# Two transformer layers on eight cores: clearing moved, transfers split by part, last normalisation regrouped

**Profiler page.** The page is one execution under the profiler, slowest core; times in us unless marked ns, Lnnn a source line. Parts: engine busy times, 40 slices in busy tenths (PEclk is TensorE's granted clock), DMA queues, the critical chain, the costliest instruction groups (busy, mean ns, idle before and its releaser), DMA issues.

```text
span 280.7 us, 6295 instructions; the slowest of 8 cores (276.3 to 280.7 us)
## 1 busy us (share of the span) xinstructions
PE 257.7 (92%) x2387; PEld 216.9 (77%) x2387; DVE 189.9 (68%) x474; ACT 157.8 (56%) x309; POOL 62.2 (22%) x70
## 2 busy tenths in 40 slices
PE   6478799999999989999999999989999999999991
PEld 4367678898978879868887876777788777989990
DVE  3388998997877668798999963458887114264224
ACT  2140258472742654768427687992335999992530
POOL 6276551341552332051000020400000003000000
PEclk9889799999999999999999999999999999999998
DMA  4889898000000000045100000131300000000000
GB/s 97 251 225 278 150 289 262 2 2 0 1 2 2 0 2 0 2 154 164 60 2 19 2 21 0 77 116 75 112 4 19 21 2 2 2 0 19 4 0 19
DMA packets 13516, 17.27 MB, mean 62 GB/s; under 512 B 2016, under 2 KB 8560, under 8 KB 13488
## 3 DMA queue, kind: packets, MB, share of 16 engines
q1 hardware_dynamic: 12688, 16.50, 20.5%
q10 hardware_dynamic: 800, 0.39, 0.5%
HBM read 14.00 MB, written 2.36 MB: 58 GB/s over the span
## 4 chain that ended last, share of the span: by engine, by line
PE 73%; DVE 10%; DMA 6%; ACT 4%; issue 3%; SPq 1%; POOL 1%; ACTq 1%; DVEq 0%; POOLq 0%
PE up_bank L1065 13%; PE down_bank L1084 10%; PE value_bank L1084 9%; PE score L1065 6%; PE score L916 5%; PE value_bank L983 4%; DMA wv<-in_L_attn_Wv 3%; PE small L848 3%; PE score L1017 3%; PE score L957 3%; PE value_bank L976 3%; PE score L1031 2%; PE score L903 2%; DVE pm L1276 2%; PE small L840 2%
## 5 line engine op out<-in xcount | busy, mean ns | idle before, releaser
L593 ACT ACTIVATE probs<-score 128x1024 f32<-128x1024 f32 x48 | 47.7, 1023 | 17.8 <-PE score L957 13.7
L1065 PE MATMUL up_bank<-hidT,w 128*128 128x256 f32 x176 | 46.9, 389 | 0.8 <-ACT half_up L568 0.4
L1316 DVE TENSOR_REDUCE most<-score 128x4 f32<-128x1024 f32 x32 | 38.1, 1221 | 5.3 <-PE score L1017 3.8
L715 POOL TENSOR_TENSOR rstd<-ve,half 128x2 f32<-128x2 f32 x12 | 8.6, 720 | 148.6 <-DVE ve L1216 148.5
L568 ACT ACTIVATE half_up<-up_bank,half_b 128x256 f32<-128x256 f32 x64 | 26.9, 474 | 24.4 <-PE up_bank L1065 22.1
L1065 PEld LDWEIGHTS up_bank<-hidT,w 128*128 128x128 f32 x176 | 30.2, 190 | 6.3 <-ACT half_up L568 1.8
L1084 PE MATMUL down_bank<-w,hT 128*128 128x128 f32 x256 | 32.9, 277 | 0.0
L1084 PE MATMUL value_bank<-w,hT 128*128 128x128 f32 x256 | 32.8, 277 | 0.0
L1084 PEld LDWEIGHTS down_bank<-w,hT 128*128 128x128 f32 x256 | 31.1, 192 | 1.5 <-issue 0.2
L1084 PEld LDWEIGHTS value_bank<-w,hT 128*128 128x128 f32 x256 | 30.9, 192 | 1.1
L1395 DVE SCALAR_TENSOR_TENSOR hT<-tanh_up,half_up 128x512 f32<-128x512 f32 x32 | 22.4, 705 | 3.7 <-ACT tanh_up L576 2.9
(11 more groups left out here) (174 smaller groups left out, 415.0 us busy)
## 6 DMA issues: line engine op xcount, KB each, us to landing
w<-in_L_ffn_w SPq DMA_DIRECT2D x2, 1024.0 KB, 11.5
w<-in_L_ffn_We SPq DMA_DIRECT2D x2, 1024.0 KB, 12.0
by_head<-halves SPq DMA_DIRECT2D x4, 512.0 KB, 2.9
ks<-by_head SPq DMA_DIRECT2D x12, 128.0 KB, 2.7
qs<-by_head SPq DMA_DIRECT2D x12, 128.0 KB, 2.7
qs<-mostT SPq DMA_DIRECT2D x4, 128.0 KB, 2.6
rows<-in_rows SPq DMA_DIRECT2D x1, 448.0 KB, 6.4
rows<-in_rows SPq DMA_DIRECT2D x1, 320.0 KB, 9.5
```

Of the source, the lines that this page charges most:

```text
L593: act.activation(probs[:, x % KEPT, :], src[:, :], ACT.Exp, scale=SCALE).then_inc(probs_ready.sem, 1)
L1065: last = pe.matmul(hidden_bank(i)[:, (ft % 2) * L:(ft % 2 + 1) * L], w1[:, layer_of(f), e, ft * P:(ft + 1) * P], hidT[:, f % B, :], start= ...
L1316: v.tensor_reduce(most[:, att % 2, :, PAIR * jp:PAIR * jp + PAIR, g].rearrange("p t e -> p e t"), score_of(("most", m)).rearrange("p (e t ...
```

**Timings so far.**

| what | value |
|---|---|
| time, median of 3 runs | 281.33 us (280.44 to 281.67) |
| profiled execution: its time | 282.46 us |
| its span on the slowest core | 280.7 us (cores: 276.3 to 280.7) |
| TensorE busy (PE) | 257.7 us, 92% |
| VectorE busy (DVE) | 189.9 us, 68% |
| ScalarE busy (ACT) | 157.8 us, 56% |
| GpSimd busy (POOL) | 62.2 us, 22% |
| chain that ended last: PE, DVE, DMA | 73%, 10%, 6% |
| by_head<-halves, 4 transfers | 512 KB each, 2.9 us to landing |
| ks<-by_head and qs<-by_head, 12 each | 128 KB each, 2.7 us to landing |

**Task.**

```python
xn = _layernorm(x)                                   # x: (16, 256, 128), 16 heads of 8
x = x + attn_relative(xn, ...) + ffn0(xn, ...)       # softmax(q k + q pos) v; top 2 of 8 experts, silu
xn = _layernorm(x)
x = x + attn1(xn, ...) + ffn1(xn, ...)
# ffn1:
out1 = _layernorm(x + attn_out, ln1_g, ln1_b)
acc = sum over the top 2 experts of gate * (gelu(out1 @ We1[e] + be1[e]) @ We2[e] + be2[e])
return _layernorm(out1 + acc, ln2_g, ln2_b)          # (x - m) / sqrt(v + eps) * g + b
```

**Patch.** The step place.0 goes from its place ahead of mask.0 to the one behind shift.13 and ahead of root.6, and mask.0 goes ahead of gain_n1.0. The store of halves becomes two, one for each part, each with a semaphore of its own; the four copies of high parts wait for the first, the two of low parts for the second. The last normalisation becomes (sum - mean) * gain, which needs no root, and then one pass of times root plus residual; for the second sequence the first of these goes ahead of add_o.5.

```diff
 "sync":
-        put.2 copies.2 put.3 copies.3 maxima.2 maxima.3 put.4 copies.4 put.5 copies.5 maxima.4 maxima.5 store.0 store.1
+        put_high.2 put_low.2 copies_high.2 copies_low.2 put_high.3 put_low.3 copies_high.3 copies_low.3 maxima.2 maxima.3 put_high.4 put_low.4 copies_high.4 copies_low.4 put_high.5 put_low.5 copies_high.5 copies_low.5 maxima.4 maxima.5 store.0 store.1
 "vector":
-        var_acc.2 norm_acc.2 add.24 add.25 add.26 add.27 add_b2.3 add.28 divide.23 add.29 add.30 add.31 var_acc.3
-        add_o.5 norm_acc.3
+        var_acc.2 centre_acc.2 norm_acc.2 add.24 add.25 add.26 add.27 add_b2.3 add.28 divide.23 add.29 add.30 add.31 var_acc.3
+        centre_acc.3 add_o.5 norm_acc.3
 "gpsimd":
-        root.0 copy_wk.0 root.1 far.0 spread_copy.0 gain_n1.0 place.0 mask.0 mask.1 half_b1.0 root.2 mask.2 shift.0
+        root.0 copy_wk.0 root.1 far.0 spread_copy.0 mask.0 gain_n1.0 mask.1 half_b1.0 root.2 mask.2 shift.0
...
-        shift.7 shift.8 mask.6 shift.9 shift.10 mask.7 shift.11 shift.12 shift.13 root.6 clear.3 shift.14 shift.15
+        shift.7 shift.8 mask.6 shift.9 shift.10 mask.7 shift.11 shift.12 shift.13 place.0 root.6 clear.3 shift.14 shift.15
...
-            def put(att):
-                sp.wait_ge(qk_low.sem, qk_low.at(att - 2, 1))
-                sp.dma_start(by_head[att - 2], halves[:, :, :, :].bitcast(f32)).then_inc(halves_out.sem, 16)
+            def put(att, part, made, out_):
+                sp.wait_ge(made.sem, made.at(att - 2, 1))
+                sp.dma_start(by_head[att - 2, :, :, part, :], halves[:, :, part, :].bitcast(f32)).then_inc(out_.sem, 16)
-            def copies(att):
-                sp.wait_ge(cleared.sem, cleared.at(att - 2, 1))
-                sp.wait_ge(halves_out.sem, halves_out.at(att - 2, 16))
+            def copies(att, own, out_):
+                if own == 0:
+                    sp.wait_ge(cleared.sem, cleared.at(att - 2, 1))
+                    if att > 2:
+                        sp.wait_ge(copies_landed.sem, copies_landed.at(att - 2, 0))
+                sp.wait_ge(out_.sem, out_.at(att - 2, 16))
                 for parts, which, kinds in ((ks, 1, (0, 0, 1)), (qs, 0, (0, 1, 0))):
                     for r, part in enumerate(kinds):
-                        src = by_head[att - 2, :, which, part, :].rearrange("(m g) t -> m g t", g=G)
-                        sp.dma_start(parts[r::PARTS, att % 2, :, :].bitcast(f32), src).then_inc(copies_landed.sem, 16)
+                        if part == own:
+                            src = by_head[att - 2, :, which, part, :].rearrange("(m g) t -> m g t", g=G)
+                            sp.dma_start(parts[r::PARTS, att % 2, :, :].bitcast(f32), src).then_inc(copies_landed.sem, 16)
...
             def high(att):
-                    act.wait_ge(halves_out.sem, halves_out.at(att - 2, 0))
+                    act.wait_ge(highs_out.sem, highs_out.at(att - 2, 0))
             def low(att):
+                if att > 2:
+                    v.wait_ge(lows_out.sem, lows_out.at(att - 2, 0))
...
+                elif what == "centre_acc":
+                    g = rows[:, ROWS.index("L1_ffn_ln2_g"), :]
+                    for t in range(T):
+                        last = v.scalar_tensor_tensor(n1[:, b, t, :], acc[:, b, t, :], mv[:, t, 0:1], g, ALU.subtract, ALU.mult)
+                    link(last)
                 elif what == "norm_acc":
-                    link(norm(tiles(acc[:, b]), n1[:, b]))
-                    link(v.tensor_tensor(n1[:, b], n1[:, b], row("L1_ffn_ln2_g"), ALU.mult))
-                    v.tensor_tensor(batch(i), res[:, b], n1[:, b], ALU.add).then_inc(out_ready.sem, 1)
+                    done[rstd_ready] += 1
+                    v.wait_ge(rstd_ready, done[rstd_ready])
+                    for t in range(T):
+                        last = v.scalar_tensor_tensor(batch(i)[:, t, :], n1[:, b, t, :], rstd[:, t:t + 1], res[:, b, t, :],
+                                                      ALU.mult, ALU.add)
+                    last.then_inc(out_ready.sem, 1)
```

More of the change, by code:

```diff
@@ L360, in build @@
         copies_landed, maxima_landed = signal("copies_landed", 16 * SPREAD_COPIES), signal("maxima_landed", 16)
-        halves_out = signal("halves_out", 16)
+        highs_out, lows_out = signal("highs_out", 16), signal("lows_out", 16)
         most_done, most_taken, most_split, most_turned, mostT_out = (
@@ L498, in _ @@
             for what, i in work("sync"):
[L499 to L502, removed]
+                if what == "put_high":
+                    put(i, 0, qk_high, highs_out)
+                elif what == "put_low":
+                    put(i, 1, qk_low, lows_out)
+                elif what == "copies_high":
+                    copies(i, 0, highs_out)
+                elif what == "copies_low":
+                    copies(i, 1, lows_out)
                 elif what == "maxima":
```

**Estimate beforehand.** The prediction took different waits to bound the kernel at the change's four places and summed 281.3 - 1.1 + 1.0 - 1.05 - 0.8 = 279.3 us, stated as 279.2 us. The range was 277.2 to 281.1 us.

**After the run.** Faster: a run takes 0.92% less time than it did.

The changed kernel takes 279.36 us (median of 11 runs) against 281.33 us before; the ratio is 0.9908, 95% interval 0.9880 to 0.9936. The profiled execution of the changed kernel took 279.48 us.

What follows compares the result with a forecast made beforehand.

Steps and rivals of the forecast that it cites:

- Start: First query group's scores wait behind a VectorE chain held by GpSimd's clearing; moving the clearing away takes back 1.1 us.
- Middle: Clearing right ahead of a root starts that root up to 2.1 us later; gaps absorb about half; cost 1.0 us.
- Copies: Before the second sequence's layer-one work, storing high parts first starts six copies 1.05 us earlier; gain 1.05 us.
- End: Last normalisation, product and sum: one 0.60 us pass stays behind the root, two of 0.43 us go; gain 0.8 us.

**Why the prediction came out right, and where its steps missed.**

The forecast was 279.2 us (its terms add up to 279.35); 279.36 were measured. Of its four terms two held in size and mechanism, one was half seen, and one named a mechanism that was not needed. That the total met the forecast so closely is in part luck: the start gained 1.06 us more than its term, and the way behind it read 0.80 us longer, to which no term answers.

**Main cause.** Three stretches became shorter, by the stages of all eight cores: the start of the kernel, from the first taking of values to the first maxima, where GpSimd's clearing and second masking no longer hold VectorE's passes (2.16 us shorter, part of it by TensorE's clock); the stage that ends with TensorE's wait for the copies of queries and keys (1.13 us); and the end (0.66 us, and 0.35 between the last sum and the end of the span). Against them stand 1.16 us where the clearing now runs, ahead of a root, and 0.80 us on the way to layer one. With only GpSimd's old order put back the kernel took 280.49 us, with only the common store 279.83, with only the old end 280.64, against 279.36; the intervals of these ratios overlap that of the changed kernel, so the sizes rest on the stages. With the clearing moved on into a gap of GpSimd the stage at its new place fell from 7.85 to 6.68 us, which shows the 1.16 us to be the price of that place; the kernel took 277.52 us (four runs).

**Start, predicted -1.1, measured -2.16, net -1.36.** The prediction said that VectorE's small variance operation was held by GpSimd's clearing, and that the later maskings, though earlier too, were off the path. The first half is shown: the operation took 1.28 to 1.62 us on the eight cores before and 0.17 to 0.51 after, and 0.19 to 0.73 with the clearing at its old place in four pieces. The Trainium skill ("SBUF — State Buffer", section "Who interferes with whom") says the two engines share a pair of ports, and that whoever issues first has it for the whole instruction; these durations agree.

The second half is wrong. With the clearing in pieces, VectorE's next operation with two inputs in SBUF was caught by the second masking (1.70 to 1.72 us instead of 0.43 on six cores), and the first maxima came 10.39 to 10.72 us after the first values on the five of these six cores with the clock still up. With the clearing in one piece, at the same place, the two cores with the clock up and the variance operation held read 10.42 and 10.47: ending the first hold alone gave nothing there. The changed kernel has both maskings done before this add, and reads 8.9. So the second masking had to come earlier, and that was a term of the sum. By GpSimd's list it is the clearing's departure that brings it forward; what the swap of the first masking with the gain's passes adds was not tested alone.

On the slowest core of either profile, where the clock was low during the start both before and after, the start went from 11.16 to 9.91 us: 1.25 us, near the forecast's 1.1.

The rest of the start's gain goes with the clock. On six cores before, TensorE was at half clock (1.2 GHz) for a while ahead of the first maxima; after, on one. The start took 10.96 to 11.52 us on those six and 10.27 and 10.45 on the other two; after, 9.91 on the one and 8.90 to 8.99 on the seven. The granted clock by stretch (from and to, length, busy times of PE, PEld, DVE, ACT, POOL, then the clock, DMA share, GB/s) of one core before:

```profile
16.00:19.00 3.00, 1.80 (x9) 1.24 (x10) 2.64 (x5) 0.00 (x0) 2.73 (x5) 1.00 0.95 186
19.00:22.40 3.40, 3.40 (x16) 3.21 (x15) 2.13 (x5) 0.00 (x0) 2.54 (x3) 0.50 0.90 268
```

and of the same core after:

```profile
16.00:19.00 3.00, 2.84 (x21) 2.48 (x21) 2.49 (x5) 0.00 (x0) 2.83 (x3) 1.00 0.94 207
...
22.00:24.00 2.00, 0.43 (x3) 0.23 (x2) 1.97 (x5) 0.00 (x0) 1.85 (x1) 1.00 1.03 336
24.00:28.00 4.00, 3.50 (x10) 2.25 (x11) 3.59 (x10) 1.43 (x2) 2.11 (x3) 0.53 0.82 220
28.00:31.00 3.00, 3.00 (x16) 3.00 (x15) 2.75 (x9) 0.62 (x1) 0.69 (x1) 0.50 0.76 138
```

TensorE was busy 1.80 of 3 us ahead of the low stretch before, and 2.84 of 3 in the same place after, where the clock stays up. It then falls behind the idle stretch of 22 to 24 us, and low it runs through dense scoring. The way took 88.49 us in this profile, but 87.51 to 87.75 in the four other kernels with the same early start (common store, old end, clearing in the gap, high parts held back), against 87.69 before. So the 0.80 us are not a fixed price of the early start. On three cores the clock stays low there for longer than on the others, and these read 88.54 to 88.70; but two others read 88.48 and 88.50. That the clock takes all of the 0.80 us is not shown.

**Middle, predicted +1.0, measured +1.16.** The clearing delays the root, VectorE waits 1.84 us for it, and gaps behind it absorb part, as said. With the clearing some 10 us earlier, in a GpSimd gap, the stage fell from 7.85 to 6.68 us.

**Copies, predicted -1.05, measured -1.13 in the stage, for another reason.** The prediction held that the gain comes from storing the high parts about 1 us before the low ones, so that the copies start earlier. With both stores started together the stage was still 70.15 us, with no recorded wait on any core. With one common store the wait was there on four cores of eight (0.37 to 1.81 us; before on seven, 0.58 to 1.91), and the median stage was already 70.12. So what two stores buy is mostly that no core draws the long wait, and the time moved by 0.5 us, within the noise. The earlier start of the high parts' store buys margin: the last copy landed 0.7 to 1.9 us ahead of TensorE's work with it, 0.1 to 1.1 without. Part of the shorter stage comes from the later low parts at its beginning: with two stores it reads 70.38 to 70.39 where the clearing does not delay them, and 70.15 where it does. Where no core waits for the copies, one store reads 69.83 to 70.02 there, so the two stores give 0.1 to 0.3 us back elsewhere. Why the copies behind one store land late on some cores stays open; in the slowest core before, issuing the six took 4.78 us instead of 3.71.

**End, predicted -0.8, measured -0.66, and -0.35 not foreseen.** The passes behind the root went from three to one as said; but the centring in the root's shadow pushes the add behind the root: the last pass starts 1.29 us after the variance operation, where the first of the three started 1.04 after it. The prediction counted 0.06 us for this and not 0.25. The 0.35 us between the last sum and the end of the span are gained in every kernel with two stores per attention and not with one (2.64 us), with the old end and the new alike. They lie behind the landing of the last store, from which to the end of the span it takes 0.73 to 0.78 us with one store per attention and 0.41 to 0.42 with two; what in the transfers' change causes this was not found.

**What to carry to other kernels.**

When a VectorE operation is many times longer than its like, as here 1.28 us for 0.17, look for a GpSimd instruction that ends at the same time: the hold shows as duration, not as idle time, and taking away one hold may only expose the next, so walk the VectorE chain to its first real wait before taking credit. Work that is moved off a path needs a gap at its new place; here a place two steps earlier in the same list took back 1.17 us of a stage, as much as one of the three gains. Price a term by stages between the same instructions on all cores; the time alone, with intervals 0.5 to 1 per cent wide here, could not tell the terms apart.

**What the runs showed of the hardware that was not expected.**

A VectorE operation on 128x2 elements (0.17 us alone) took up to 1.62 us beside a GpSimd clearing, and an add of two 128x256 tiles in SBUF (0.43 us alone) up to 1.72 us beside a GpSimd masking. The spread passes that read PSUM took 0.69 us in each of these stretches, beside the masking or not.

Behind one 512 KB store the six 128 KB copies took 4.2 to 5.0 us to issue on fifteen of sixteen cores (3.69 on the other), and 3.7 to 3.8 us behind two 256 KB stores that started one after the other, on all but two of forty (4.94 and 5.25). When those two started together, one copy on each core again took 1.07 to 1.98 us to issue instead of 0.6.
